# Last stage: values of a group in one bank, context blocks side by side, normalisations on ScalarE

## The diff under test

The values of a whole group go into one bank, in 64 products of 32 columns that read wv in place (wv4 and its setup on GpSimd are gone); ScalarE copies them in four activations of 32 partitions each, one for each head of four, into a VB that now holds a whole group and is set by VectorE once ahead of the stage. The products of scores and contexts come in another order, so that neighbours write different blocks of 32 partitions. The three normalisations move from VectorE to ScalarE, with a small VectorE operation for the bias -mean x rstd; the last one is followed by two wide VectorE operations for gamma and beta. The lists of all four engines and the table of banks are ordered anew. The table names a bank for one V in place of V0 to V3.

```diff
-        xmT = part(2 * GN).rearrange("p (c n) -> p c n", c=2); QT = part(GN); KM = part(GB * HP * S).rearrange("p (b h k) -> p b h k", h=HP, k=S)
+        xmT = part(2 * GN).rearrange("p (c n) -> p c n", c=2); QT = sb("QT", [P, GN]); KM = part(GB * HP * S).rearrange("p (b h k) -> p b h k", h=HP, k=S)
         Sc = part(2 * H * S).rearrange("p (c h k) -> p c h k", c=2, h=H)
-        PT = part(HJ * P).rearrange("p (j q) -> p j q", j=HJ)
-
-        VB = part(2 * BT * HJ * GV).rearrange("p (c b j v) -> p c b j v", c=2, b=BT, j=HJ)
-        wv4 = sb("wv4", [P, HP, HJ, HP, HD])
+        PT = hTw[:, 0, :].rearrange("p (j q) -> p j q", j=HJ)
+
+        VB = part(GB * HJ * GV).rearrange("p (s b j v) -> p s b j v", s=GT, b=BT, j=HJ)
...
-            ("K", 1), ("V2", 2), ("Q", 1), ("Y", 4), ("C1", 2), ("P2", 2), ("R", 1), ("U", 5), ("T2", 3), ("C2", 2),
-            ("V3", 2), ("P3", 2), ("V0", 1), ("T3", 4), ("F0", 3), ("F1", 3), ("C3", 2), ("P0", 1), ("F2", 3),
-            ("CT", 2), ("F3", 3), ("C0", 1), ("T1", 0), ("O", 2), ("V1", 1), ("P1", 1), ("D", 4),
+            ("C2", 4), ("F1", 5), ("F2", 5), ("C3", 4), ("F3", 5), ("CT", 4), ("D", 6), ("T1", 2), ("O", 4),
+            ("V", 3), ("P0", 3), ("K", 2), ("Y", 5), ("P1", 3), ("C0", 3), ("Q", 2), ("U", 6), ("T2", 4), ("T3", 5),
+            ("C1", 3), ("R", 2), ("P2", 3), ("F0", 4), ("P3", 3),
...
-            def copy_v(g, s):
-
-                after(act, c_v, g, s + 1)
-                two_back(act, c_pv, g, s)
-                read(act.activation(VB[:, s % 2, :, :, 0:HP * HD], bank(f"V{s}", g)[:, :].rearrange("p (b j v) -> p b j v", b=BT, j=HJ), ACT.Copy), f"V{s}", g)
+            def copy_v(g, h):
+
+                after(act, c_v, g)
+                after(act, c_pv, g - 1)
+                ins = act.activation(VB[S * h:S * h + S, :, :, :, h * HD:(h + 1) * HD].rearrange("p s b j v -> p (s b j) v"),
+                                     bank("V", g)[S * h:S * h + S, :].rearrange("p (n v) -> p n v", v=HD), ACT.Copy)
+                if h == HP - 1:
+                    read(ins, "V", g)
...
+            def normalise_z(g):
+
+                after(act, o_nm, g)
+                after(act, o_b, g - 2)
+                act.wait_ge(out_done[g % 2], (g // 2) * 16 + 16)
+                for s in range(GT):
+                    act.activation(ot[:, g % 2, s, :], z[:, s, :], ACT.Identity, bias=nmr3[:, s:s + 1], scale=rstd3[:, s:s + 1]).then_inc(o_zn.sem, 1)
+
+            def normalise_1(g):
+
+                after(act, c_nm, g)
+                after(act, t1, g - 1)
+                for s in range(GT):
+                    act.activation(xn[:, s, :], X[:, g * GT + s, :], ACT.Identity, bias=nmr1[:, s:s + 1], scale=rstd[:, s:s + 1]).then_inc(c_xn.sem, 1)
+
+            def normalise_2(g):
+
+                after(act, d_nm, g)
+                after(act, t2, g - 1)
+                for s in range(GT):
+                    act.activation(xn2[:, s, :], x2[:, s, :], ACT.Identity, bias=nmr2[:, s:s + 1], scale=rstd2[:, s:s + 1]).then_inc(d_xn.sem, 1)
...
+            dve.memset(VB[:, :, :, :, :], 0.0).then_inc(vb_ones, 1)
...
-            def normalise_1(g):
+            def mean_1(g):
 
                 after(dve, c_rstd, g)
-                after(dve, t1, g - 1)
-                normalise(lambda s: xn[:, s, :], lambda s: tile_of(g, s), c_xn, g)
+                after(dve, c_xn, g - 1)
+                dve.scalar_tensor_tensor(out=nmr1[:, :], in0=mv[:, :, 0], scalar=-1.0, in1=rstd[:, :], op0=ALU.mult, op1=ALU.mult).then_inc(c_nm.sem, 1)
...
-            def centre_z(g):
-
-                after(dve, o_st, g, 2 * GT)
-                for s in range(GT):
-                    dve.scalar_tensor_tensor(out=z[:, s, :], in0=z[:, s, :], scalar=mv3[:, s, 0:1], in1=rows[:, 2, :],
-                                             op0=ALU.subtract, op1=ALU.mult).then_inc(o_zn.sem, 1)
+            def shift_z(g):
+
+                after(dve, o_rstd, g)
+                after(dve, o_zn, g - 1)
+                dve.scalar_tensor_tensor(out=nmr3[:, :], in0=mv3[:, :, 0], scalar=-1.0, in1=rstd3[:, :], op0=ALU.mult, op1=ALU.mult).then_inc(o_nm.sem, 1)
 
             def result(g):
 
-                after(dve, o_rstd, g)
-                dve.wait_ge(out_done[g % 2], (g // 2) * 16 + 16)
-                for s in range(GT):
-                    after(dve, o_zn, g, s + 1)
-                    ins = dve.scalar_tensor_tensor(out=ot[:, g % 2, s, :], in0=z[:, s, :], scalar=rstd3[:, s:s + 1], in1=rows[:, 3, :],
-                                                   op0=ALU.mult, op1=ALU.add)
-                ins.then_inc(o_b.sem, 1)
+                after(dve, o_zn, g)
+                dve.tensor_tensor(ot[:, g % 2, :, :], ot[:, g % 2, :, :], rows[:, 2:3, :].broadcast_to([P, GT, D]), ALU.mult).then_inc(o_g.sem, 1)
+                after(dve, o_g, g)
+                dve.tensor_tensor(ot[:, g % 2, :, :], ot[:, g % 2, :, :], rows[:, 3:4, :].broadcast_to([P, GT, D]), ALU.add).then_inc(o_b.sem, 1)
...
-                for b in range(BT):
-                    for j in range(HJ):
+                for r in range(HJ):
+                    for b in range(BT):
+                        j = (b + r) % HJ
                         lo = s * P + b * S
                         ins = pe.matmul(PS[S * b:S * b + S, j, 0:P], QT[32 * j:32 * j + 32, lo:lo + S],
                                         KM[32 * j:32 * j + 32, s * BT + b, :, :].rearrange("d h k -> d (h k)"), start=True, stop=True)
...
-            def values(g, s):
+            def values(g):
 
                 after(pe, c_xm, g)
-                free(f"V{s}", g)
-                for b in range(BT):
-                    lo = s * P + b * S
+                free("V", g)
+                for n in range(GB):
                     for h in range(HP):
-                        ins = pe.matmul(bank(f"V{s}", g)[S * h:S * h + S, b * D:(b + 1) * D], xmT[:, g % 2, lo:lo + S],
-                                        wv4[:, h, :, :, :].rearrange("d j h v -> d (j h v)"), start=True, stop=True)
+                        ins = pe.matmul(bank("V", g)[S * h:S * h + S, n * HJ * HD:(n + 1) * HJ * HD], xmT[:, g % 2, n * S:n * S + S],
+                                        wv[:, :].rearrange("d (j h v) -> d h j v", j=HJ, h=HP)[:, h, :, :], start=True, stop=True)
                 ins.then_inc(c_v.sem, 1)
...
-                for b in range(BT):
-                    for j in range(HJ):
-                        ins = pe.matmul(bank(f"C{s}", g)[S * b:S * b + S, j * GV:(j + 1) * GV], PT[:, j, b * S:b * S + S], VB[:, s % 2, b, j, :],
+                for j in range(HJ):
+                    for b in range(BT):
+                        ins = pe.matmul(bank(f"C{s}", g)[S * b:S * b + S, j * GV:(j + 1) * GV], PT[:, j, b * S:b * S + S], VB[:, s, b, j, :],
```

More of the change, by code:

```diff
@@ L643, in iteration @@
                 if within(i - 3):
-                    subtract(i - 3, 2)
+                    subtract(i - 3, 1)
                 if within(i):
@@ L655, in iteration @@
                 if within(i - 3):
+                    subtract(i - 3, 2)
+                if within(i - 3):
                     subtract(i - 3, 3)
@@ L670, in iteration @@
                     power(i - 1, c_st, ve, rstd, c_rstd)
+                if within(i - 5):
+                    add_domains(i - 5)
+                if within(i - 6):
+                    power(i - 6, o_st, ve3, rstd3, o_rstd)
                 if within(i):
                     gather(i, 7)
+                if within(i - 4):
+                    add_b2(i - 4)
                 if within(i - 2):
-                    subtract(i - 2, 1)
-                if within(i - 6):
-                    power(i - 6, o_st, ve3, rstd3, o_rstd)
+                    subtract(i - 2, 0)
             for i in range(ROUNDS):
@@ L851, in adapter @@
                 read(ins, "D", g)
-            def iteration(i):
[L855 to L894, removed]
@@ L895, in iteration @@
+            def normalise_2(g):
[3 more added lines that the diff above has]
+                    act.activation(xn2[:, s, :], x2[:, s, :], ACT.Identity, bias=nmr2[:, s:s + 1], scale=rstd2[:, s:s + 1]).then_inc(d_xn.sem, 1)
+            def iteration(i):
                 if within(i - 3):
                     copy_pT(i - 3, 3)
+                if within(i - 4):
+                    gelu(i - 4, 1)
+                if within(i - 4):
+                    gelu(i - 4, 2)
+                if within(i - 1):
+                    normalise_1(i - 1)
+                if within(i - 3):
+                    copy_context(i - 3)
+                if within(i - 4):
+                    gelu(i - 4, 3)
+                if within(i - 5):
+                    adapter(i - 5)
+                if within(i - 2):
+                    exps(i - 2, 0)
+                if within(i - 2):
+                    exps(i - 2, 1)
@@ L899, in iteration @@
                 if within(i - 2):
-                    exps(i - 2, 0)
+                    copy_v(i - 2, 1)
```

(180 more changed lines are left out.)

35 lines of the change are left out of this document (11 added, 24 removed).

## The computation

```python
x = _L0_cond_ref(...)            # norms, then the two best of 8 experts of each token
# L1: rotation of each four features by cos and sin of theta and phi
# L2: attention of 16 heads of 8 over S = 32 tokens, and a feed-forward part
x = _ln(src) * (1.0 + scale) + shift
q, k, v = x @ Wq + bq, x @ Wk + bk, x @ Wv + bv
scores = where(mask, -inf, q @ k.T / sqrt(8) + attention_bias)
x = x + (softmax(scores) @ v) @ Wo + bo
x = x + _gelu2((_ln(x) * g2 + beta2) @ W1 + b1) @ W2 + b2
# L3: adapter of 32 features with a matrix for each domain, then a norm
hidden = gelu(x @ down_W.T + down_b)
hidden = hidden @ expert_W[domain].T + expert_b[domain] + domain_emb[domain]
x = hidden @ up_W.T + up_b + x
return (x - mu) * rsqrt(var + 1e-5) * ln_gamma + ln_beta
```

## Baseline

| | before |
|---|---|
| device time, median of 3 | 580.71 us |
| profiled execution, its own time | 580.5 us |
| its span | 578.7 us |
| TensorE (PE) busy | 422.0 us (73%) |
| VectorE (DVE) busy | 366.5 us (63%) |
| ScalarE (ACT) busy | 300.1 us (52%) |
| GpSimd (POOL) busy | 325.9 us (56%) |
| chain that ended last, share of PE | 62% |

### One profiled run, no edit

The page is one execution under the profiler, slowest core; times in us unless marked ns, Lnnn a source line. Parts: engine busy times, 40 slices in busy tenths (PEclk is TensorE's granted clock), DMA queues, the critical chain, the costliest instruction groups (busy, mean ns, idle before and its releaser), DMA issues.

```text
span 578.7 us, 17950 instructions
## 1 busy us (share of the span) xinstructions
PE 422.0 (73%) x5519; PEld 335.1 (58%) x5520; DVE 366.5 (63%) x1086; ACT 300.1 (52%) x532; POOL 325.9 (56%) x385
## 2 busy tenths in 40 slices
PE   0323242342999988999997058999999999999980
PEld 0212131232888877888886026767777767778750
DVE  0478888768344434444442368999889999856563
ACT  0441222211566655666664035576777888876760
POOL 3577766675677990600002788777768665333330
PEclk9999999999999999999998567999999999999996
DMA  6489777742355333222111111101100100000011
GB/s 161 86 260 169 146 140 139 141 99 78 98 127 131 88 75 79 72 68 63 58 51 35 48 42 29 36 22 25 25 21 25 41 12 20 21 3 20 4 35 36
DMA packets 119191, 40.92 MB, mean 71 GB/s; under 512 B 86702, under 2 KB 113186, under 8 KB 119138
## 3 DMA queue, kind: packets, MB, share of 16 engines
q1 hardware_dynamic: 113906, 29.43, 23.1%
q0 software_dynamic: 5232, 10.77, 6.6%
HBM read 27.90 MB, written 12.27 MB: 69 GB/s over the span
## 4 chain that ended last, share of the span: by engine, by line
PE 62%; DVE 16%; issue 7%; SPq 4%; POOL 4%; ACT 3%; DMA 2%; DVEq 1%; POOLq 0%; ACTq 0%
PE W L1459 12%; PE PS L1468 10%; PE W L1570 5%; PE W L1529 5%; PE W L1579 5%; PE W L1548 4%; PE PS L1387 3%; PE W L1538 3%; PE W L1493 3%; PE PS L1518 2%; DVE xn L942 2%; SPq L385 2%; PE PS L1452 2%; POOL ROOM L601 1%; PE W L1506 1%
## 5 line engine op out<-in xcount | busy, mean ns | idle before, releaser
L1459 PE MATMUL W<-EXP,hid 128*128 x568 | 81.7, 287 | 10.2 <-issue 6.5
L1146 DVE TENSOR_TENSOR hid<-PS,B1E 128x512 f32<-128x512 f32 x71 | 49.1, 691 | 60.2 <-PE PS L1468 43.2
L1459 PEld LDWEIGHTS W<-EXP,hid 128*128 128x128 f32 x568 | 69.5, 193 | 22.9 <-issue 21.9
L1468 PE MATMUL PS<-ROOM 128*128 128x128 f32 x568 | 77.6, 281 | 0.9 <-ACT ROOM L766 0.9
L556 POOL DMA_INDIRECT expert_in_rows<-ROOM,pos_g x64 | 63.9, 999 | 24.2 <-issue 18.8
L770 ACT ACTIVATE hid<-hid 128x512 f32<-128x512 f32 x71 | 44.7, 630 | 55.0 <-DVE hid L1146 54.4
L1468 PEld LDWEIGHTS PS<-ROOM 128*128 128x128 f32 x568 | 71.4, 197 | 1.6 <-issue 1.6
L774 ACT ACTIVATE ROOM<-EXP 128x512 f32 x72 | 45.3, 630 | 11.3 <-DVE eight_at L1108 4.2
L623 POOL TENSOR_TENSOR EXP<-EXP,mx 128x512 f32<-128x512 f32 x32 | 33.7, 1052 | 31.1 <-DVE mx L1221 30.8
L582 POOL TENSOR_TENSOR BIAS<-BIAS,ot x32 | 39.4, 1266 | 15.9 <-DMA BIAS<-fside_Bx16xSxS_dram 15.9
L1154 DVE TENSOR_TENSOR ROOM<-W,B2E 128x128 f32<-128x128 f32 x71 | 20.7, 291 | 36.5 <-PE W L1459 22.2
(11 more groups left out here) (282 smaller groups left out, 974.3 us busy)
## 6 DMA issues: line engine op xcount, KB each, us to landing
BIAS<-fside_Bx16xSxS_dram SPq DMA_DIRECT2D x128, 64.0 KB
ROOM<-expert_in_rows SPq DMA_DIRECT2D x71, 64.0 KB
expert_out_rows<-ROOM SPq DMA_DIRECT2D x71, 64.0 KB
EXP<-L_cond_exp_w_dram SPq DMA_DIRECT2D x1, 2048.0 KB, 9.3
out_dram<-ot SPq DMA_DIRECT2D x8, 256.0 KB, 2.3
expert_in_rows<-ROOM,pos_g POOLq DMA_INDIRECT x64
w<-L_cond_W_dram SPq DMA_DIRECT2D x2, 256.0 KB
B2E<-L_cond_exp_b_dram SPq DMA_DIRECT2D x1, 512.0 KB, 8.1
```

The lines of the kernel that those rows point to most:

```text
L1146: dve.tensor_tensor(hid[:, 0, 2 + c, :].rearrange("p (c n) -> p c n", c=FC), PS[:, c, :].rearrange("p (c n) -> p c n", c=FC), bc(B1E[:, ba ...
L1459: ins = pe.matmul(W[2 + c][:, 0:P], hid[:, 0, 2 + c, k * P:(k + 1) * P], W2E[:, bass.ds(last_expert, 1), k, :].rearrange("p o d -> p (o d) ...
L1468: ins = pe.matmul(PS[:, c, k * P:(k + 1) * P], w1_slot[c][:, k * P:(k + 1) * P], tile_inT[:, c, :], start=True, stop=True)
```

## Timing with the edit

Slower: a run takes 0.88% more time than it did.

| | before | after |
|---|---|---|
| device time, median | 580.71 us | 585.41 us (5 runs, 583.05 to 588.14) |
| ratio to before, 95% interval | | 1.0088 (1.005 to 1.0127) |
| profiled execution, its own time | 580.5 us | 588.14 us |
| its span | 578.7 us | 586.4 us |
| PE busy | 422.0 us | 410.4 us |

What follows compares the result with a forecast made beforehand. TensorE bounds the last stage's 26.3 us rounds until ScalarE takes over at 24.1 us, giving 24.3 us rounds. 580.7 - 14 (rounds) + 3 (ends) - 1 (setup) = 568.7 us; predicted 568.5 us, range 559 to 577 us.

Steps and rivals of the forecast that it cites:

- TensorE set the pace before: Last stage: TensorE, busy for all of a 20.00 us window, sets the 26.3 us round, repeated for each of eight groups.
- The loads of the engines: Per round of the last stage after the change: TensorE 23.7 us, VectorE some 21.5 us, ScalarE 24.1 us.
- I took 2.6 us a round off TensorE: Products of values and contexts: two thirds of the 3.8 us a round saved if both reached the scores' pace.
- its twelve new activations: ScalarE, each round: twelve added activations at up to 0.37 us each, about 4 us; one table load fewer returns 1.28 us.
- I estimate a round of 24.3 us: Last stage: ScalarE becomes the next limit at 24.1 us, close to TensorE's 23.7 us, giving rounds of 24.3 us.
- 14 us were to be saved in the rounds: Last stage: seven steady rounds each save 2.0 us, 14 us in all.
- The ends: First and last group: a longer normalisation, with added VectorE and ScalarE operations, costs about 3 us in all.
- the setup: Setup: a little GpSimd work is dropped, saving about 1 us.
- The strongest way to a slower time: Rounds: four value copies and twelve normalisations make each wait for ScalarE at 27 us, about 587 us; slower at 0.08.
- Its other clause: Rounds, within the slower case of about 587 us: results cross engines once more often; slower at 0.08.

## Afterwards

### Why the prediction was wrong

The prediction was 568.5 us, faster at 0.87; measured were 585.4 us, 0.9% slower than before.

The main cause: the rest of the change makes the engines wait for each other, and that takes back more than the faster products give. With the new order of the products of scores and contexts alone, in the old lists, the kernel took 572.8 us; all the rest of the change added 12.6 us to that. The largest piece that was measured by itself is the values of a whole group in one bank, which tie four tiles together: put into the old lists beside the new order they made it 580.4 us, 7.6 us more, although TensorE had 12.0 us less to do.

- That TensorE set the pace before was right. It was busy for all of a 20 us window, and the reordered products alone brought 8.3 us. It then was still busy for 98.5 of 99.5 us, VectorE for 93.5.
- The loads of the engines were sized well. I took 2.6 us a round off TensorE and expected 23.7 us; in four rounds it was busy for 23.6 us each. ScalarE was forecast at 24.1 and had 23.6, its twelve new activations at 0.41 us each where 0.37 was assumed. VectorE was forecast at 21.5 and had 20.0. The blocks of products shrank by more than 2.6 us: contexts from a block of 0.92 us to 0.47 (3.7 to 15.7 / 8 = 2.0 us a group), values from 36.1 / 8 = 4.5 to 12.9 / 8 = 1.6 us, together 4.6 us. Why TensorE's busy time shows only 2.7 of these is not shown.
- The step that failed is "I estimate a round of 24.3 us". It took the round as the load of the fullest engine. The four rounds took 25.95 us each with 23.6 us of TensorE and of ScalarE. Behind 485 us, with few gathers left on GpSimd and ScalarE busy for 95%, rounds were indeed 24.4 and 24.1 us (the second no shorter than before); between 406 and 485 us they were 25.2, 27.4 and 26.8 us, with no engine full. The prediction read the moved steps only for what they cost and never for what they now stand behind: a small VectorE operation waits for GpSimd's power, which stands behind gathers; a context stands behind it; TensorE's transposition waits for that context, and the scores behind it keep VectorE waiting. VectorE's wait for its scores went from 1.9 to 15.0 us in 120 us.
- In the sum, 14 us were to be saved in the rounds. From the first to the last group's second feed-forward product the profiles show 157.1 us after and 156.9 before: nothing saved.
- The ends were put at 3 us more and the setup at 1 us less. The profiles, of which that of after is its slowest run, show 6.6 us more up to the first group's second feed-forward product and 0.9 us behind the last group's. The filling of the pipeline was priced only by its longer norm; it also began 1.5 us later and ran at a granted clock of 0.67 from 343 to 393 us, where before it was 0.93. The 1 us of setup was not seen.
- The strongest way to a slower time, rounds of 27 us that wait for a full ScalarE, gave about 587 us. That this lies near 585.4 us is luck: ScalarE had 23.6 us a round, and with two norms put back on VectorE the changed kernel took 594.0 us, 8.6 us more. Its other clause, that results cross engines once more often, names a part of the path that the trace shows, but had no price of its own.

What is shown, and what is not. That places in a list can weigh this much is shown: two norms moved to ScalarE in the old lists took 609.1 us at one place and 574.6 us a few steps earlier, the latter 1.8 us more than with them on VectorE. That values of a whole group cost is shown for the old lists (7.6 us), at the one place that was tried. Together these two are 9.4 of the 12.6 us, if they count the same in the new lists; whether the new lists themselves cost anything was not isolated, and neither were the last norm's new form and VectorE's setup of VB. Beside the kernel with the reordered products alone, the profile of the changed kernel is 17.0 us longer: 8.0 us up to the first group's second feed-forward product, 8.6 us from there to the last group's, 0.4 us behind. With context products put back into the old order in the changed kernel, these products took 13.8 us longer and the kernel 4.8 us, so TensorE's work still counts in part. What the clock costs is open: with filler products on TensorE its mean rose from 0.929 to 0.951 and the kernel took 587.3 us, no less. Which of the steps in the new lists costs how much was only read from the trace (GpSimd's gather ahead of the power, the norm's operation ahead of a context); no kernel with a repaired list was run.

### What to carry to other kernels

Where engines run fixed lists, a relieved engine gives time only if the round has no loop of waits longer than the next engine's load; before crediting a saving, follow one round through the lists and ask of each moved step what it now stands behind. Try the local part of such a change alone in the old lists first: here a few lines brought 8.3 us and the rest took it back. Price the filling of the pipeline apart from its rounds: of the 17.0 us between the profile of the changed kernel and that of the kernel with the reordered products alone, 8.0 were lost in it. And neighbours in a row of narrow products should write different blocks of partitions.

### What the runs showed of the hardware

- Narrow products that take turns between blocks of 32 partitions overlap. 64 products of 36 columns took 29.5 / 8 = 3.7 us a group with four neighbours on one block, and 15.7 / 8 = 2.0 us when they alternated, 31 ns each. The Trainium skill, "TensorEngine Tiling (Array Packing)", section Key Properties, says that different tiles of the array can run weight loads and products in parallel; the trace agrees, and shows in addition that this depends on the order in which they are issued. The mean of a record stayed at 201 to 206 ns, so the gain is seen only in the busy time of the group.
- A VectorE operation on 128x4 elements took 1.28 us from 471.45 us, beside a GpSimd addition from 471.41 to 472.70 us; it ended 0.03 us behind it. The same operation took 0.17 us at 338.14 us, between two of GpSimd's. The Trainium skill, "SBUF — State Buffer", section "Who interferes with whom", says that a VectorE instruction with two SBUF inputs contends with a GpSimd instruction that reads SBUF, for ports that only one of them holds at a time; this trace agrees. So a tiny operation is not cheap where GpSimd works.
- ScalarE took 0.41 us for 128x128 elements from SBUF (13.2 us for 32, 1.65 us for a run of four), VectorE 0.30 us for the same norm in the first group (1.19 us for four). Over all eight groups of the kernel before VectorE needed 0.52 us each (16.6 us for 32), so in the rounds ScalarE's were the shorter.
